# The row broadcast of a weight slab, behind the third output tile instead of the first

### Which function is being tuned?

```python
def ffn(x, W1, b1, W2, b2, scale):          # x: B, 2048, 1024; W1: 4096, 1024; W2: 1024, 4096
    lt = x[:, 1:17, :]
    even, odd = lt[:, ::2, :], lt[:, 1::2, :]
    m1 = (even[:, :4, :, None] * odd[:, :4, None, :]).reshape(B, 4096, 1024)
    m2 = (even[:, 4:, :, None] * odd[:, 4:, None, :]).reshape(B, 1024, 4096)
    h = gelu(einsum('bsd,hd->bsh', x, W1) + scale * einsum('bsd,bhd->bsh', x, m1) + b1)
    return einsum('bsh,oh->bso', h, W2) + scale * einsum('bsh,boh->bso', h, m2) + b2

x = x + 0.5 * ffn(layernorm(x), ...)
x = x + attention(layernorm(x), ...)        # causal, 8 heads of 128
x = x + 0.5 * ffn(layernorm(x), ...)
```

### What does the change do?

In an up-projection quad that broadcasts a row, the broadcast is issued behind the third of the four output tiles, no longer behind the first. This holds for every entry of `makes`, those of the `fresh` groups too. The order of VectorE's work, the down projection's broadcasts and everything else stay as they are.

```diff
                             m.then_inc(g["h_mm"].sem, g["h_mm"].up((f, ti, q, nh, i)))
                             freed[i] = ("gelu", (f, ti, q, nh, i))
-                            if i == 0 and (q, nh) in makes:
+                            if i == 2 and (q, nh) in makes:
                                 even_row(base + makes[(q, nh)])
```

### What does the profiler show before the change?

How to read it: one execution, slowest core, us unless ns; L and a number is a source line. 1 busy time by engine, 2 the same in 40 slices (tenths; PEclk the granted TensorE clock), 3 DMA queues, 4 the chain that set the end, 5 groups by cost and what they waited for, 6 DMA issues and landing times.

```text
span 2868.3 us, 40479 instructions; the slowest of 8 cores (2857.4 to 2868.3 us)
## 1 busy us (share of the span) xinstructions
PE 2736.1 (95%) x13072; PEld 1212.3 (42%) x13072; DVE 1638.0 (57%) x2320; ACT 1097.5 (38%) x1793; POOL 34.5 (1%) x61
## 2 busy tenths in 40 slices
PE   4999999999998899999999999999999988999999
PEld 1444444444443344444444444444444433444444
DVE  6457447547666845743753663565666767456343
ACT  3331332356665233133223213323666742321320
POOL 0000000000000000000000000000000000000000
PEclk9999999999999999999999999999999999999999
DMA  5734434201000154653674344331000103445433
GB/s 165 218 120 147 162 124 132 39 16 31 16 16 30 59 177 139 216 177 137 202 217 147 108 159 154 124 103 30 16 15 16 45 1 118 153 148 199 147 132 132
DMA packets 58052, 321.62 MB, mean 112 GB/s; under 512 B 6528, under 2 KB 6656, under 8 KB 25088
## 3 DMA queue, kind: packets, MB, share of 16 engines
q1 hardware_dynamic: 43648, 281.29, 29.1%
q0 software_dynamic: 14208, 37.75, 5.9%
HBM read 319.02 MB, written 16.78 MB: 117 GB/s over the span
## 4 chain that ended last, share of the span: by engine, by line
PE 89%; DVE 7%; issue 2%; ACT 1%; DMA 1%; SPq 0%; DVEq 0%; ACTq 0%
PE ps L476 31%; PE ps L460 30%; PE ps L537 8%; PE ps L580 4%; PE ps L594 3%; PE ps L507 3%; PE ps L533 3%; DVE wb L904 2%; PE ps L410 1%; PE ps L387 1%; DVE tA L1053 1%; PE ps L610 1%; PE ps L376 1%; DVE nrm L1011 1%; PE ps L618 1%
## 5 line engine op out<-in xcount | busy, mean ns | idle before, releaser
L904 DVE SCALAR_TENSOR_TENSOR wb<-ps,oddc,xn 128x512 bf16<-128x512 f32 x1024 | 691.9, 743 | 489.7 <-PE ps L410 457.4
L460 PE MATMUL ps<-xn,wb 128*128 128x512 bf16 x4096 | 914.0, 384 | 23.3 <-DVE xn L880 13.3
L476 PE MATMUL ps<-arena,wb 128*128 128x512 bf16 x4096 | 912.9, 380 | 0.0
L460 PEld LDWEIGHTS ps<-xn,wb 128*128 128x128 bf16 x4096 | 404.0, 99 | 525.4 <-issue 56.4
L476 PEld LDWEIGHTS ps<-arena,wb 128*128 128x128 bf16 x4096 | 402.0, 98 | 500.9 <-issue 28.8
L725 ACT ACTIVATE arena<-ps,small 128x512 bf16<-128x512 f32 x512 | 351.6, 687 | 576.6 <-PE ps L460 576.5
L811 ACT ACTIVATE pb<-ps,negm 128x512 bf16<-128x512 f32 (+3 forms) x640 | 371.5, 623 | 153.7 <-PE ps L580 107.0
L733 ACT ACTIVATE pb<-ps,b2half 128x512 f32<-128x512 f32 x128 | 87.9, 687 | 666.3 <-PE ps L476 666.3
L959 DVE TENSOR_TENSOR R<-R,pb 128x512 f32<-128x512 f32 x128 | 88.6, 692 | 376.6 <-ACT pb L733 376.5
L537 PE MATMUL ps<-xn,wb 128*128 128x512 bf16 x1024 | 251.0, 380 | 3.0 <-ACT arena L781 1.8
L594 PE MATMUL ps<-pb,arena 128*128 128x512 bf16 (+3 forms) x640 | 226.2, 354 | 7.7 <-DVE arena L1056 6.8
(11 more groups left out here) (81 smaller groups left out, 1346.0 us busy)
## 6 DMA issues: line engine op xcount, KB each, us to landing
xn<-wall SPq DMA_DIRECT2D x256, 1024.0 KB, 5.0
wb<-wall POOLq DMA_DIRECT2D x16, 1024.0 KB, 8.7
outT<-R POOLq DMA_DIRECT2D x24, 512.0 KB, 4.0
R<-xT SPq DMA_DIRECT2D x16, 512.0 KB, 8.8
R<-xT POOLq DMA_DIRECT2D x16, 512.0 KB, 6.4
outT<-R SPq DMA_DIRECT2D x16, 256.0 KB, 7.8
meanf<-mean_f SPq DMA_DIRECT2D x1, 64.0 KB, 7.0
meanb<-mean_bf SPq DMA_DIRECT2D x1, 32.0 KB, 7.6
```

The costliest lines, as they stand in the source:

```text
L460: m = pe.matmul(ps[i][:, :], wt[:, cc * 512 + i * 128: cc * 512 + (i + 1) * 128], xsl(st, cc, t0 + nh * 512), start=(cc == 0), stop=(cc == ...
L476: m = pe.matmul(ps[b][:, :], wt[:, k * 128:(k + 1) * 128], h_act(k // 4 + 8 * (k % 4), nh), start=(k == 0), stop=(k == HC - 1))
L904: i = dve.scalar_tensor_tensor(wb[n % 3][:, cc * 512:(cc + 1) * 512], ps[4][:, :], odd[:, i0 * 8 + cc: i0 * 8 + cc + 1], F[half][:, k * 51 ...
```

### What were the times without the change?

| what | before |
|---|---|
| time, median of 3 runs | 2876.24 us (2872.38 to 2877.41) |
| span of the profiled execution, slowest core | 2868.3 us (8 cores: 2857.4 to 2868.3) |
| TensorE matmuls (PE) busy | 2736.1 us, 95% |
| VectorE (DVE) busy | 1638.0 us, 57% |
| ScalarE (ACT) busy | 1097.5 us, 38% |
| chain that ended last, by engine | PE 89%, DVE 7%, issue 2%, ACT 1%, DMA 1% |
| mean granted TensorE clock by core | 0.986 to 0.990 |

### What was expected?

TensorE, busy 95% of the span, was taken to bound the stretches where the change acts. A gain of 16.5 us less 9 us at the openings gave about 7.5 us off 2876.2: 2868.7 us, range 2861 to 2876.

### Faster or slower?

New time over old: 0.9949, so faster.

The ratio of the changed kernel's time to that of the kernel before is 0.9949, with a 95% interval of 0.9932 to 0.9967: about 14.7 us less (9.5 to 19.6 us, from 2877.8 us). The runs that count took 2860.56, 2862.23 and 2862.74 us, against 2872.38 to 2877.8 us; runs of either kernel in which the clock of a die was held down (3093 to 3290 us before, 2969 to 3360 us after) are left out. Forecast were 7.5 us less, 2868.7 us, in a range of 2861 to 2876.

What follows compares the result with a forecast made beforehand.

Steps and rivals of the forecast that it cites:

- All five waits should vanish: Row broadcast (line 410) in groups resuming after a down projection: five waits of about 2.7 us, 13.7 us together, would go.
- 3.5 us later is still early: Elsewhere a slab is made two slabs ahead, so a broadcast two tiles, 3.5 us, later was claimed still early.
- I estimate 3 us more back: Matmuls running slowly behind some of the five waits: without the pause, 3 us more gained.
- Together 8 us, perhaps 1 us more: Three openings still normalizing: later slab-one broadcast is paid, about 1.6, 2.1 and 4.5 us, perhaps 1 us in slower matmuls.
- the one more: At the three openings: perhaps 1 us more lost in slower matmuls, on top of 8 us.
- its 4.5 us: Loss at the opening where VectorE runs eight operations without a gap, on matmuls still slow: about 4.5 us.
- 16.5 less 9: Whole kernel: gain of about 16.5 us at the five waits less 9 us at the openings, about 7.5 us off.
- The case for a slower kernel: Openings absorb nothing, cost 4.7 us each, run slow 1.5 us longer; no clock back: 18.6 against 13.7, 2881 us; chance 0.06.

### Why was the prediction right, and where its sizes were off?

The main cause: in the five token groups that follow a down projection without a pause, TensorE no longer waits for VectorE to finish the second weight slab (slab one) and so to free PSUM bank 4. These five groups took 158.6 us in all for their first four quads (a quad is four output tiles of one slab for 512 tokens) before and 140.4 us after, 18.2 us less on the mean of the eight cores. With only the first two broadcasts of these groups moved, the same 18.2 us went and the mean core, the mean span of the eight cores over repeated runs, fell by 18.4 us (ratio of the times 0.9931). With the broadcasts where they were and VectorE's half slab put ahead of its residual add, so that the bank came free in time, the ratio was 0.9932. So it is the bank, not the place in the quad.

**"All five waits should vanish", 13.7 us: right.** The forecast was that a broadcast two tiles later finds the bank free. None of the five waits is left; three tiles run, and the broadcast comes 0.7 us after VectorE's last operation. But the forecast looked at each group's first broadcast alone. With only that one moved, the next one waited in two of the five groups, 3.74 us on one core, because VectorE waited 8.19 us there for the weights of slab two; GpSimd issues stores and loads of whole sequences beside these two groups. The five groups then kept 12.6 us of 18.2. The change moves that broadcast too; the forecast's "3.5 us later is still early" was right of the later slabs, but it missed that two of these moves were needed.

**"I estimate 3 us more back" from slow matmuls: too small.** 18.2 us less 13.7 us of waits is 4.5 us. Not all of it is slow matmuls: on cores without them the first two quads of a group took 16.88 us, which is 14.03, the wait of 2.69 us and 0.16 us more. Five times 0.16 us is 0.8 us, so the slow matmuls are about 3.7 us. Before, on one core, the granted clock was 1.00 ahead of such a wait and 0.57, mostly the lower level of 1.2 GHz, in the 3.5 us behind it; the first two quads of one and the same group took 17.16 to 20.08 us on the eight cores, against 14.03 on all of them after. The Trainium skill, "TensorE: Matmul & The Clock Gate", Part 1, says that how many matmuls run slow changes from run to run with the phase at the kernel's start. The spread over the cores within that group agrees with it, but two other groups don't: in two traces with the waits in place, none of the 16 cores ran slowly behind the wait near 290 us and all 16 did behind the one near 1700 us. No run here shows the phase itself, and what decides stays open. With the broadcast behind the second tile waits of 0.96 to 1.24 us were left, and no slow matmuls behind them on any core.

**"Together 8 us, perhaps 1 us more" at the three openings where the second half of the activations isn't normalized yet: right in kind, too large.** The forecast was that a later broadcast is paid there, since VectorE makes the slab first and normalizes only then. The traces show 0.9, 2.3 and 2.8 us, 6.05 in all, where 1.6, 4.5 and 2.1 us and the one more were forecast. The term most off is the second: its 4.5 us took the matmuls for slow, as they were on the core that was read. In the trace of the change no core ran slowly up to the broadcast of this opening, and VectorE waited 4.55 us for it, where it had waited 2.15: 2.4 us more, not 4.5. That isn't so in every execution: with these three broadcasts moved alone, five of eight cores did run slowly there, VectorE waited about 7.5 us on them, and the opening cost 3.0 us on the mean core. Moved alone, the three cost 6.2 us in the trace and 3.7 us on the mean core of all runs, but the time stayed (ratio 1.0001, interval 0.9991 to 1.0011), since the slowest core stood 3.9 us above the mean core and not 7.4. So what the openings take from the time of the whole change is open: nothing by this run; about 5 us by its ratio of 0.9949 beside 0.9931 with the first two broadcasts of the five other groups alone, whose intervals overlap.

**The sum.** With the measured sizes it is 18.2 less 6.05, 12.2 us, within the interval of the time's 9.5 to 19.6 us, and the mean core fell by 11.2 us; 16.5 less 9 gave 7.5 (13.7 and 3 are 16.7, not 16.5). Both errors went the same way, so the mechanism and its sign held, while the times, 2860.6 to 2862.7 us, lie at the low end of the forecast range of 2861 to 2876. The case for a slower kernel, openings that absorb nothing and no clock won back in the five groups, did not happen in either half.

### What carries over to other kernels?

When an engine still reads the only bank that the next small matmul may write, find for each such matmul when the bank comes free, and issue it just behind that; work that needs nothing of the bank can go first. A wait that is removed can bring out the next: look at the following uses of the same bank in the group whose loads are latest. Where one edit moves a thing in stages of opposite needs (here groups that follow a down projection, and openings that still normalize), price each alone: the first two broadcasts of the five groups, ten in all, took the mean core to 2848.9 us by themselves, against 2856.8 us with every one moved.

### What was not expected of the hardware?

A wait of 2.69 to 2.97 us cost more than itself on some cores, up to 2.9 us more (20.08 against 17.16 us for the first two quads of one group), with a granted clock of 0.51 and 0.57 in the 3.4 and 3.5 us behind two such waits, and only 0.16 us more on others; waits of 0.96 to 1.24 us brought no slow matmuls on any of 8 cores. Length alone doesn't order them: in the run with only the first broadcasts of the five groups moved, a wait of 3.30 us was followed by a clock of 1.00, and one of 2.30 us on another core by 0.55 over 3.5 us. And the slowest of eight equal cores stood 7.4 us above their mean in 14 runs of the kernel before, as much as the forecast gain, and 5.3 us in a second set of eight: two profiled spans, one execution each, showed a difference of 7.2 us where the mean core of repeated runs showed 11.2.
